# Second cross attention: output projected per pair by a folded matrix, residual and LayerNorm per pair inside the loop, expert layer started from the first half

**Trace summary.** One profiled execution on the slowest core, in us unless ns is written; L12 is line 12 of the kernel. 1 busy time (PEld: TensorE's weight loads), 2 busy tenths in 40 slices (PEclk: granted clock), 3 DMA queues, 4 the chain that ended last, 5 costly groups with the idle time before them and its releaser, 6 DMA issues.

```text
span 1077.7 us, 19266 instructions
## 1 busy us (share of the span) xinstructions
PE 1009.7 (94%) x6720; PEld 824.0 (76%) x6720; DVE 700.7 (65%) x1638; ACT 599.0 (56%) x1342; POOL 320.6 (30%) x284
## 2 busy tenths in 40 slices
PE   6788899999999999999999999998999998679987
PEld 4454788988988988888888898895577784457757
DVE  4843878878878878887888887871221126654387
ACT  3533766766766676676676676670133333425464
POOL 8203043233323313313314324310311125510041
PEclk9999999999999999999999999999999998899999
DMA  5000001011011010010100100000235570059100
GB/s 140 2 30 30 28 30 58 29 34 52 29 43 42 29 53 32 33 53 29 56 29 29 57 29 29 29 1 1 74 84 161 161 212 1 2 172 259 29 1 19
DMA packets 25581, 59.47 MB, mean 55 GB/s; under 512 B 2980, under 2 KB 16292, under 8 KB 25540
## 3 DMA queue, kind: packets, MB, share of 16 engines
q1 hardware_dynamic: 25540, 58.91, 17.7%
HBM read 58.44 MB, written 0.46 MB: 55 GB/s over the span
## 4 chain that ended last, share of the span: by engine, by line
PE 76%; DVE 13%; issue 4%; ACT 3%; POOL 2%; DMA 1%; SPq 1%; DVEq 0%; POOLq 0%; ACTq 0%
PE psum L1359 12%; PE psum L1351 7%; PE psum L1367 6%; PE psum L1369 6%; PE psum L1368 6%; PE psum L1353 6%; PE psum L1352 6%; PE psum L1498 5%; PE psum L1486 5%; DVE work L968 3%; PE psum L1442 2%; PE psum L1458 2%; PE psum L1540 2%; PE psum L1560 2%; DVE pTB_lo L984 2%
## 5 line engine op out<-in xcount | busy, mean ns | idle before, releaser
L968 DVE TENSOR_REDUCE work<-psum 128x1 f32<-128x500 f32 x336 | 224.8, 676 | 103.9 <-PE psum L1353 103.9
L686 ACT ACTIVATE work<-psum,work 128x500 f32<-128x500 f32 x336 | 223.3, 680 | 46.4 <-DVE work L970 46.4
L1359 PEld LDWEIGHTS psum<-ident_sb,work 128*125 128x125 f32 x1344 | 193.8, 187 | 22.8
L1359 PE MATMUL psum<-ident_sb,work 128*125 128x128 f32 x1344 | 196.6, 273 | 0.0
L1351 PE MATMUL psum<-cT_hi,q_hi 128*128 128x500 f32 x336 | 152.6, 454 | 11.1 <-ACT work L686 8.7
L693 ACT ACTIVATE pTB_hi<-psum 125x512 fp32r<-125x512 f32 x192 | 111.4, 599 | 79.2 <-PE psum L1359 76.8
L1353 PE MATMUL psum<-cT_hi,q_lo 128*128 128x500 f32 x336 | 130.8, 389 | 0.0
L1352 PE MATMUL psum<-cT_lo,q_hi 128*128 128x500 f32 x336 | 130.5, 389 | 0.0
L693 ACT ACTIVATE pTA_hi<-psum 125x512 fp32r<-125x512 f32 x144 | 86.3, 599 | 72.2 <-PE psum L1359 70.0
L984 DVE TENSOR_TENSOR pTB_lo<-psum,pTB_hi 125x512 fp32r<-125x512 f32 x192 | 119.8, 680 | 4.9 <-ACT pTB_hi L693 4.9
L502 POOL CAST cn_hi<-craw 125x768 fp32r<-125x768 f32 x32 | 26.4, 826 | 221.3 <-PE psum L1369 119.9
(11 more groups left out here) (239 smaller groups left out, 1786.6 us busy)
## 6 DMA issues: line engine op xcount, KB each, us to landing
craw<-ctx_in SPq DMA_DIRECT2D x16, 750.0 KB
ctraw<-ctxT_in SPq DMA_DIRECT2D x16, 750.0 KB, 4.2
ect<-ctxT_in SPq DMA_DIRECT2D x16, 750.0 KB, 6.9
ecr<-ctx_in SPq DMA_DIRECT2D x16, 672.0 KB
w1s<-w_in SPq DMA_DIRECT2D x8, 256.0 KB, 3.5
w2s<-w_in SPq DMA_DIRECT2D x8, 256.0 KB, 2.9
ecr<-ctx_in SPq DMA_DIRECT2D x16, 78.0 KB
fw_sb<-fw_in SPq DMA_DIRECT2D x2, 512.0 KB, 5.1
```

The lines of the kernel that those rows point to most:

```text
L686: A.activation(prow[t % 2][:, c * CW:(c + 1) * CW], bank[c][:, 0:CW], ACT.Exp, bias=nmax[:, t % 2:t % 2 + 1], accum_out=csum[:, t, c:c + 1 ...
L968: V.reduce_max(cmax[:, t % 2, c:c + 1], bank[c][:, 0:CW], AX.X).then_inc(chunk_max, 1)
L1359: ins = T.transpose(bank[3 + c][0:KW, j * P:(j + 1) * P], prow[t % 2][:, (CB * c + j) * KW:(CB * c + j + 1) * KW], ident[:])
```

**Old kernel.**

| what | value |
|---|---|
| median of 3 runs | 1076.96 us (1076.36 to 1078.78) |
| the profiled execution | 1079.63 us |
| its span | 1077.7 us |
| mean granted clock of TensorE | 0.982 |
| PE busy | 1009.7 us (94%) |
| DVE busy | 700.7 us (65%) |
| ACT busy | 599.0 us (56%) |
| POOL busy | 320.6 us (30%) |

**Task.**

```python
x = x + _L1_xattn_ref(ctx, ctx, _layernorm(x), Wk, Wv, bv, Wq, bq, Wo, bo)
x = x + _L1_ffn_ref(_layernorm(x), router_w, rn_g, rn_b, w1, ln_g, ln_b, w2, on_g, on_b)

def _L1_xattn_ref(k, v, q, Wk, Wv, bv, Wq, bq, Wo, bo):
    kp = jnp.einsum('bsd,ed->bse', k, Wk)
    vp = jnp.einsum('bsd,ed->bse', v, Wv) + bv
    qp = jnp.einsum('bsd,ed->bse', q, Wq) + bq
    probs = jax.nn.softmax(jnp.einsum('bqd,bkd->bqk', qp, kp) * scale, axis=-1)
    ctx = jnp.einsum('bqk,bkd->bqd', probs, vp)
    return jnp.einsum('bqd,ed->bqe', ctx, Wo) + bo

def _L1_ffn_ref(h, router_w, rn_g, rn_b, w1, ln_g, ln_b, w2, on_g, on_b):
    # 4 experts of 128 -> 256 -> 128, LayerNorm and relu on the 256; two of them
    # are chosen per token by softmax(layer_norm(h) @ router_w.T), their outputs
    # are mixed, and the mix is normalised again
    ...
```

**Patch.** Wv and Wo are folded into one matrix (and bv with Wo into the bias) ahead of the loop, with two products on TensorE. In each step of the loop the weighed rows of pair i - 1 are turned, projected by the folded matrix and added to X; VectorE computes their mean and variance, GpSimd the powers for that pair alone, and VectorE the two normalised copies one step later. The products of the eight pairs at once, the 20 warming products and the LayerNorm over halves behind the loop are gone. The first half's tokens are turned ahead of the last weighing, and the first hidden products of the expert layer begin directly behind the loop, with the last pair finished between them. The bank order of the expert layer changes, and its tile 3 now stands ahead of the router's products. Cut to its core:

```diff
-    H_BANKS = (4, 6, 2)
-    F_BANKS = (2, 3, 4, 5)
+    H_BANKS = (4, 2, 6)
+    F_BANKS = (6, 7, 4, 5)
+    FOLD_BANKS = (3, 4)
...
-        wvxT = sb("wvxT_sb", [P, D])
+        wvx = sb("wvx_sb", [P, D])
         woxT = sb("woxT_sb", [P, D])
         xbias = sb("xbias", [P, D])
+        wvox = wvo_flat[:, 0:D]
...
-        eo = sb("eo", [CP, PAIRS, D], F32, sE)
-        qx = sb("qx", [P, BATCH, SLOT], scope=sE)
+        eo = [sb(f"eo{s}", [CP, D], F32, sE) for s in range(2)]
         erow = [sb(f"erow{s}", [CP, KEYS], F32, sE) for s in range(2)]
-        with ExitStack() as after:
-            eon = sb("eon", [P, BATCH, SLOT], F32, after)
-            vpT = sb("vpT", [P, BATCH, SLOT], F32, after)
+        eoT = [sb(f"eoT{s}", [P, CP], F32, sE) for s in range(2)]
...
-                sp.wait_ge(x_updated, 8 + HALF_TILES * (h + 1))
+                sp.wait_ge(x_updated, 14 + HALF_TILES * (h + 1))
...
-            pool.wait_ge(wx_loaded, 5 * DMA)
+            pool.wait_ge(xbias_ready, 1)
             pool.wait_ge(ln_out, 6 * PAIRS)
             G.tensor_tensor(X[:], X[:], xbias[:].unsqueeze(1).to_broadcast([P, PAIRS, D]), ALU.add).then_inc(bias_added, 1)
 
-            rsqrt()
-            rsqrt(1)
+            both = lambda v, t: v[:].rearrange("p (k t) -> p k t", t=PAIRS)[:, :, t]
+            for t in range(PAIRS):
+                rsqrts[0] += 2
+                pool.wait_ge(ln_vare, rsqrts[0])
+                G.tensor_tensor(both(rstd, t), both(vare, t), neghalf[:, 0:2], ALU.pow).then_inc(ln_rstd, 1)
...
+            act.wait_ge(wvox_psum, 1)
+            A.activation(wvox, bank[FOLD_BANKS[0]][:, 0:D], ACT.Copy).then_inc(wvox_ready, 1)
             to_d_major()
...
+            def turned_out(i):
+                act.wait_ge(eoT_psum, i + 1)
+                A.activation(eoT[i % 2][:], bank[6 + i % 2][:, P:P + CP], ACT.Copy).then_inc(eoT_ready, 1)
+
+            def tokens_last(h):
+                turns[0] += 1
+                act.wait_ge(zT_psum, turns[0])
+                A.activation(HT[:, HALF * h:HALF * (h + 1), :].rearrange("p a b -> p (a b)"), bank[h][:], ACT.Copy).then_inc(zT_ready, 1)
+
+            def router_tokens(h):
+                act.wait_ge(rT_psum, h + 1)
+                A.activation(RT[:, HALF * h:HALF * (h + 1), :].rearrange("p a b -> p (a b)"), bank[0][:], ACT.Identity,
+                             scale=col_at["f_rn_g"], bias=col_at["f_rn_b"]).then_inc(rT_ready, 1)
+
             probabilities1(0)
             for i in range(PAIRS):
                 transposed1(i)
+                if i:
+                    turned_out(i - 1)
                 if i < PAIRS - 1:
                     probabilities1(i + 1)
-            for h in range(2):
-                act.wait_ge(eoT_psum, h + 1)
-                A.activation(eon[:, HALF * h:HALF * (h + 1), :].rearrange("p a b -> p (a b)"), bank[h][:], ACT.Copy).then_inc(eon_ready, 1)
-            for h in range(2):
-                act.wait_ge(vp_psum, h + 1)
-                A.activation(halves(vpT, h), half_bank(2 + h), ACT.Identity, bias=col_at["e_bv"]).then_inc(vp_ready, 1)
-
-            to_d_major()
-            for h in range(2):
-                act.wait_ge(rT_psum, h + 1)
-                A.activation(RT[:, HALF * h:HALF * (h + 1), :].rearrange("p a b -> p (a b)"), bank[h][:], ACT.Identity,
-                             scale=col_at["f_rn_g"], bias=col_at["f_rn_b"]).then_inc(rT_ready, 1)
+            tokens_last(0)
+            turned_out(PAIRS - 1)
+            router_tokens(0)
+            tokens_last(1)
+            router_tokens(1)
...
             def clear_pads():
                 link(V.memset(qx[:, :, SEQ:SLOT], 0.0))
+                dve.wait_ge(wx_loaded, 5 * DMA)
+                dve.wait_ge(wvox_psum, 2)
+                V.tensor_tensor(xbias[:], bank[FOLD_BANKS[1]][:, 0:D], xbias[:], ALU.add).then_inc(xbias_ready, 1)
...
-                    V.reduce_max(ecmax[:, i % 2, c:c + 1], bank[c][:, 0:CW], AX.X).then_inc(echunk_max, 1)
-                dve.wait_ge(echunk_max, CH * i + CH)
+                    V.reduce_max(ecmax[:, i % 2, c:c + 1], bank[c][:, 0:CW], AX.X).then_inc(dve_chain, 1)
+                chain[0] += CH
+                dve.wait_ge(dve_chain, chain[0])
                 V.tensor_reduce(enmax[:, i % 2:i % 2 + 1], ecmax[:, i % 2, :], AX.X, ALU.max, negate=True).then_inc(erow_max, 1)
 
             def weighed1(i):
                 n = i % 2
                 dve.wait_ge(ep_ready, CH * (i + 1))
-                V.reduce_sum(ersum0[:, n:n + 1], ecsum[:, n, :], AX.X).then_inc(ersum_done, 1)
-                dve.wait_ge(ersum_done, i + 1)
-                V.reciprocal(ersum[:, n:n + 1], ersum0[:, n:n + 1]).then_inc(ersum_ready, 1)
-                dve.wait_ge(ersum_ready, i + 1)
+                link(V.reduce_sum(ersum0[:, n:n + 1], ecsum[:, n, :], AX.X))
+                link(V.reciprocal(ersum[:, n:n + 1], ersum0[:, n:n + 1]))
                 dve.wait_ge(eo_psum, i + 1)
-                V.tensor_scalar(eo[:, i, :], bank[6 + n][:, 0:D], ersum[:, n:n + 1], None, ALU.mult).then_inc(eo_ready, 1)
+                V.tensor_scalar(eo[n][:], bank[6 + n][:, 0:D], ersum[:, n:n + 1], None, ALU.mult).then_inc(eo_ready, 1)
+
+            def finish(i):
+
+                if i == 0:
+                    dve.wait_ge(bias_added, 3)
+                dve.wait_ge(back_psum, 6 + i + 1)
+                V.tensor_tensor(X[:, i, :], X[:, i, :], bank[6 + i % 2][:, 2 * P:2 * P + D], ALU.add).then_inc(x_updated, 1)
+                updates[0] += 1
+                dve.wait_ge(x_updated, updates[0])
+                link(V.bn_stats(st[:, i, :], X[:, i, :]))
+                link(V.bn_aggr(mv[:, i, :], st[:, i, :]))
+                for kind in range(2):
+                    V.tensor_scalar(vare[:, PAIRS * kind + i:PAIRS * kind + i + 1], mv[:, i, 1:2],
+                                    (1.0, 1.0 + EPS)[kind], (EPS, EPS * EPS)[kind], ALU.mult, ALU.add).then_inc(ln_vare, 1)
+
+            def normalise_tokens(i):
+                norms[0] += 1
+                dve.wait_ge(ln_rstd, norms[0])
+                for kind, o in enumerate((Z, ZN)):
+                    V.tensor_scalar(o[:, i, :], X[:, i, :], mv[:, i, 0:1], rstd[:, kind * PAIRS + i:kind * PAIRS + i + 1],
+                                    ALU.subtract, ALU.mult).then_inc(ln_out, 1)
 
             maximum1(0)
             for i in range(PAIRS):
                 if i < PAIRS - 1:
                     maximum1(i + 1)
                 weighed1(i)
-            V.memset(vpT[:, :, SEQ:SLOT], 0.0).then_inc(vp_pads, 1)
-
-
-            for e in range(E1):
-                V.memset(gate1["rank"][:, e:e + 1], float(E1 - e)).then_inc(dve_chain, 1)
-            chain[0] += E1
-            dve.wait_ge(bias_added, 3)
-            layer_norm(X, (Z, ZN), (0, 1), add_to_x((4, 5), back_psum, (7, 8)))
-            dve.wait_ge(dve_chain, chain[0])
+                if i >= 2:
+                    normalise_tokens(i - 2)
+                if i:
+                    finish(i - 1)
...
-            for t in range(HALF_TILES):
+            normalise_tokens(PAIRS - 2)
+            statistics(0)
+            finish(PAIRS - 1)
+            for e in range(E1):
+                V.memset(gate1["rank"][:, e:e + 1], float(E1 - e)).then_inc(dve_chain, 1)
+            chain[0] += E1
+            dve.wait_ge(dve_chain, chain[0])
+            statistics(1)
+            normalise_tokens(PAIRS - 1)
+            for t in range(2, HALF_TILES):
                 statistics(t)
...
+            pe.wait_ge(wx_loaded, 5 * DMA)
+            T.matmul(bank[FOLD_BANKS[0]][:, 0:D], wvx[:], woxT[:], start=True, stop=True).then_inc(wvox_psum, 1)
+            T.matmul(bank[FOLD_BANKS[1]][:, 0:D], col_at["e_bv"].to_broadcast([P, P]), woxT[:], start=True, stop=True).then_inc(wvox_psum, 1)
             keep_warm(15)
             transpose_tokens(Z, 0, 6, zT_psum)
             pe.wait_ge(zT_ready, 10)
-            pe.wait_ge(wx_loaded, 5 * DMA)
...
                 if i >= 2:
-                    pe.wait_ge(eo_ready, i - 1)
+                    pe.wait_ge(x_updated, 6 + i - 1)
...
             def transpose_out1(i):
                 pe.wait_ge(eo_ready, i + 1)
-                ins = T.transpose(bank[i // 4][:, (i % 4) * P:(i % 4 + 1) * P], eo[:, i, :], ident[:])
-                if i % 4 == 3:
-                    ins.then_inc(eoT_psum, 1)
+                T.transpose(bank[6 + i % 2][:, P:P + CP], eo[i % 2][:], ident[:]).then_inc(eoT_psum, 1)
+
+            def project_out1(i):
+                pe.wait_ge(eoT_ready, i + 1)
+                if i == 0:
+                    pe.wait_ge(wvox_ready, 1)
+                T.matmul(bank[6 + i % 2][:, 2 * P:2 * P + D], eoT[i % 2][:], wvox, start=True, stop=True).then_inc(back_psum, 1)
+
+            def normalised(src, h, to, done):
+
+                for t in range(HALF_TILES * h, HALF_TILES * (h + 1)):
+                    pe.wait_ge(ln_out, 6 * PAIRS + 2 * (t + 1))
```

(58 more changed lines are left out.)

**Forecast.** TensorE was taken to pace the loop, with a serial tail and a chain between PE, DVE and ACT behind it. With hidden(6) earlier and the rest unchanged, 1077.0 - 3.9 = 1073.1 us, between 1070.3 and 1076.0.

**Effect.** Run time stayed within half a per cent, up by 0.29%.

The changed kernel takes 1079.66 us (median of 20 runs, 1077.81 to 1083.71) where the kernel before takes 1076.74 us (20 runs, 1073.57 to 1080.23). The ratio is 1.0029, with a 95% interval of 1.0019 to 1.0039: slower by about 3 us.

The account below looks back on a forecast made before the run.

Parts of the forecast that it names:

- That the first product of the expert layer starts about 9.3 us earlier: Behind the loop: last weighing at 1016.7 + 1.8 + 0.4 + 0.3 puts the first expert product near 1019, 9.3 us earlier.
- The folding: On the way into the loop's stage: the added fold of the matrices costs about 0.3 us.
- That the loop grows by the projections at 0.26 us each, with the transposes only moved forward: In the loop on TensorE: seven new projections at about 0.26 us each add 1.8 us; the seven output transposes only move.
- That VectorE's added work hides in the step: In each loop step: some 1.9 us more on VectorE should hide, since its work takes about 3 us of 6.79 us.
- That most of the gain is given back, since VectorE and ScalarE carry statistics and the second half's tokens ahead of the first hidden normalisation: Behind the loop: statistics at about 2 us each, then copies; first hidden tile normalised near 1029.5 instead of 1033.75.
- That hidden(6) then starts 3.9 us earlier and the rest keeps its length: In the expert layer: hidden(6) starts near 1039.4 instead of 1043.27; everything behind it keeps its length.
- The way named for a slower time, a fall of the clock when the warming products go: Last 22.3 us of PE work become 33 us at clock 0.68, about 1084 us; slower by over 0.2% given 0.07.

**Why the prediction was wrong.**

The forecast was 1073.1 us, 3.9 us faster; measured were 1079.66 us, 2.9 us slower. The main cause: the change took away 20 idle products and put a string of waits in their place, TensorE's granted clock was at 0.50 (1.2 GHz instead of 2.4) from 1028 to 1041 us in the trace, and the hidden products of tiles 3 and 4, most of those of tile 5 and the router's products ran at 1.2 GHz. With 20 idle products put into those waits the same kernel took 1074.63 us, ratio 0.9989 (0.9974 to 1.0003) to the kernel before, where the changed kernel stands at 1.0029 (1.0019 to 1.0039), and its way from the start of the loop to the last stage (the transposes of the hidden values and the second products) shrank from 92.0 to 86.3 us, with the clock at 1.00. hidden(n) below stands for the products of tile n of the hidden values.

- *That the first product of the expert layer starts about 9.3 us earlier.* Right in kind, too large. Counted from the loop's start it came 7.9 us earlier (61.4 instead of 69.3 us). The folding, forecast at 0.3 us, stands ahead of the loop and is not in this count; it took about 0.2 us (10.9 instead of 10.7 us from the last products of the stage ahead to the loop's start).
- *That the loop grows by the projections at 0.26 us each, with the transposes only moved forward.* This term was mis-sized. The step grew from 6.79 to 7.43 us, by 0.64 us instead of 0.26: a transpose that stands alone between scores and weighing takes 0.26 us, where seven in a row had cost 0.11 us each, and a lone projection 0.33 us. With both issued twice the second copies added 0.11 and 0.22 us, and the step was 7.76 us. So of 0.64 us per step, 0.15 + 0.11 = 0.26 us is what the two pay for standing alone between groups of other kinds. Why they pay it was not tested.
- *That VectorE's added work hides in the step.* Right: PE runs through the step without a wait. VectorE was busy for 4.2 us of a step instead of 2.8, 1.4 us more where 1.9 were forecast.
- *That most of the gain is given back, since VectorE and ScalarE carry statistics and the second half's tokens ahead of the first hidden normalisation.* Right. ScalarE began that normalisation 72.0 us after the loop's start against 74.7 before, 2.7 us earlier, where 4.25 us were forecast; the 1.6 us that are missing are about as much as the first product's start fell short by (1.4 us), which comes from the loop.
- *That hidden(6) then starts 3.9 us earlier and the rest keeps its length.* This is the step that failed. It took PE's products at the length that they have at the full clock, behind waits in which the text itself had PE idle. At the clock of 0.50 hidden(3) took 3.75 us instead of 1.96, the router's products 3.41 instead of 1.84 and the next two tiles 6.34 instead of 3.68. With the idle products in the waits and the clock held, hidden(6) came 82.6 us after the loop's start, against 84.2 before: 1.7 us earlier, and the last stage 2.4 us earlier. So even at the full clock the 3.9 us would have been missed: ScalarE's normalisation began 1.6 us later than forecast, and the way from there to hidden(6) was 10.5 us instead of 9.5. Why that way grew by 1.0 us was not tested.
- *The way named for a slower time, a fall of the clock when the warming products go.* It is what happened, but at another place and size: not the last 22 us of products at 0.68, but 12 us of products ahead of the last stage at 0.50, which cost 5.8 us and not 11. A slower time was given 7 chances in 100. The profile of before had the warning in it: PE's clock had means of 0.66 to 0.84 in several stretches from 900 to 950 us, a stage in which PE waited six times for ScalarE, 2.6 us at most. And without its 20 products the kernel before took about 1 us more (ratio 1.0012, 1.0000 to 1.0024, so hardly told apart from no change), with the clock at 0.50 for some 7 us.

The Trainium skill, "TensorE: Matmul & The Clock Gate", section "What's actually happening", names two states of the clock, half and full, and says that the throttled state is the default and activity releases it. The trace agrees on the levels: every window of one or two microseconds inside the slow stretch shows 0.50, and those behind it 1.00; values such as 0.85 are of windows that hold the change (in steps of 0.1 us it lies at 1041.6).

With the clock held, what is left of the change is small: 0.9989 (0.9974 to 1.0003), which is not told apart from no change by the times, though the traces have it 2.4 us ahead at the last stage, less 0.2 us for the fold.

**What to carry to other kernels.**

When idle products are removed or a dense stretch is cut into short waits, price the products behind the waits twice, once at either clock, and look first whether the profile already shows a low granted clock in a stretch with similar waits. Put the idle products into the waits that the new order makes, above all the last one ahead of the long products: 11 of them in a wait of 2.8 us were as good as 20 in three places (both kernels reached the last stage 86.3 us after the loop's start). And a single small product put between groups of another kind costs more than its share of a row of its kind (0.26 us instead of 0.11 here), so moving work into a loop that PE sets is not free even where the products are the same.

**What was not expected of the hardware.**

The clock's fall outlasted the waits by far: in the changed kernel it was at 0.50 from 1028.0 to 1041.6 us though PE had no wait from 1029.40 to 1042.6. In the kernel before without its idle products it was at 0.50 from 1021.9 to 1028.7 us, with no wait of PE from 1023.08 on. What makes the one stretch 13.6 us and the other 6.8 us long was not tested.
